# Edge counts read as five registers at once, early exponentials, and adjacency sums opened by their own first products

**Profiler page.** One profiled execution on the slowest core, in us unless ns is written; L12 is line 12 of the kernel. 1 busy time (PEld: TensorE's weight loads), 2 busy tenths in 40 slices (PEclk: granted clock), 3 DMA queues, 4 the chain that ended last, 5 costly groups with the idle time before them and its releaser, 6 DMA issues. The chain is left out here.

```text
span 957.3 us, 14571 instructions
## 1 busy us (share of the span) xinstructions
PE 888.3 (93%) x4781; PEld 685.5 (72%) x4781; DVE 682.7 (71%) x1145; ACT 498.0 (52%) x866; POOL 380.7 (40%) x326
## 2 busy tenths in 40 slices
PE   4999799999999999989999897999999999999980
PEld 3898588878877788768887786666666666666650
DVE  6966589966546768766778886587677677667675
ACT  2665289935445262452625235556656655655630
POOL 2002000086002650125511264576676676666540
PEclk9999999999999999999999999899999999999995
DMA  6433000242001420013201615699999999999868
GB/s 182 142 122 121 33 1 1 92 152 99 1 1 56 132 88 1 1 59 128 72 1 34 224 67 206 208 335 326 330 343 357 340 328 358 357 358 337 289 179 213
DMA packets 57164, 159.77 MB, mean 167 GB/s; under 512 B 13901, under 2 KB 21651, under 8 KB 48656
## 3 DMA queue, kind: packets, MB, share of 16 engines
q1 hardware_dynamic: 44725, 147.50, 44.6%
q0 software_dynamic: 12288, 11.36, 4.2%
q10 hardware_dynamic: 91, 0.13, 0.1%
HBM read 152.71 MB, written 25.58 MB: 186 GB/s over the span
## 5 line engine op out<-in xcount | busy, mean ns | idle before, releaser
L261 PE MATMUL ps<-split_operands 128*125 128x512 f32 (+5 forms) x690 | 266.7, 387 | 12.6 <-DVE split_operands L1346 4.4
L263 PE MATMUL ps<-split_operands 128*125 128x512 f32 (+5 forms) x690 | 260.8, 378 | 0.0
L262 PE MATMUL ps<-split_operands 128*125 128x512 f32 (+5 forms) x690 | 260.6, 378 | 0.0
L671 POOL DMA_INDIRECT yrow_scratch<-work,row_i x64 | 151.3, 2365 | 96.8 <-ACT work L1009 94.2
L261 PEld LDWEIGHTS ps<-split_operands 128*125 128x125 f32 (+3 forms) x690 | 129.7, 188 | 42.3 <-DVE split_operands L1346 5.1
L263 PEld LDWEIGHTS ps<-split_operands 128*125 128x125 f32 (+3 forms) x690 | 129.7, 188 | 26.5
L262 PEld LDWEIGHTS ps<-split_operands 128*125 128x125 f32 (+3 forms) x690 | 130.1, 189 | 23.6
L1571 DVE TENSOR_TENSOR gate_up_lo<-expert_weights,split_operands 128x2048 fp32r<-128x2048 f32 x64 | 146.1, 2282 | 0.5 <-ACT split_operands L991 0.5
L393 POOL TENSOR_TENSOR split_operands<-work,split_operands 128x512 fp32r<-128x512 f32 x66 | 84.0, 1302 | 144.0 <-ACT split_operands L375 135.1
L991 ACT ACTIVATE split_operands<-expert_weights 128x2048 fp32r<-128x2048 f32 x64 | 121.8, 1903 | 0.0
L2063 PE MATMUL ps<-expert_weights,work 128*117 128x512 f32 x256 | 120.3, 592 | 0.5 <-issue 0.5
(11 more groups left out here) (217 smaller groups left out, 1270.4 us busy)
## 6 DMA issues: line engine op xcount, KB each, us to landing
expert_weights<-experts_in SPq DMA_DIRECT2D x64, 1024.0 KB
expert_weights<-experts_in SPq DMA_DIRECT2D x64, 512.0 KB, 8.7
work<-w_in SPq DMA_DIRECT2D x12, 1024.0 KB, 5.1
yrow_scratch<-work SPq DMA_DIRECT2D x5, 1500.0 KB
split_operands<-yrow_scratch SPq DMA_DIRECT2D x4, 1120.0 KB
work<-cw_in SPq DMA_DIRECT2D x3, 1024.0 KB, 5.1
work<-rows_in SPq DMA_DIRECT2D x10, 256.0 KB, 5.2
work<-wmix_in SPq DMA_DIRECT2D x4, 512.0 KB, 5.3
```

What stands on the lines that cost most here:

```text
L261: pe.matmul(o, a[1], b[0], start=start, stop=False)
L262: pe.matmul(o, a[0], b[1], start=False, stop=False)
L263: return pe.matmul(o, a[0], b[0], start=False, stop=stop)
L671: pool.indirect_dma_start(yrow, bass.IndirectOffsetOnAxis(ap=row_i[:, e:e + 1], axis=0), OS[e % 4], None, bounds_check=last_row, oob_is_er ...
```

**Starting point.**

| what | value |
|---|---|
| time, median of 3 runs | 965.2 us (964.98 to 967.04) |
| the profiled execution's own time | 959.11 us |
| span of the profiled execution | 957.3 us |
| PE busy in the span | 888.3 us (93%) |
| DVE, ACT busy | 682.7 us (71%), 498.0 us (52%) |
| counting: PE's products, first and last start | 120.1 and 182.3 us, 875 of them |
| PE busy, 107 to 113 us | 3.37 of 6.00 us, granted clock 1.00 |
| PE busy, 113 to 120 us | 3.89 of 7.00 us, granted clock 0.76 |
| PE busy, 120 to 133 us | 12.59 of 13.00 us, granted clock 0.87 |
| PE busy, 133 to 145 us | 10.80 of 12.00 us, granted clock 1.00 |
| PE busy, 190 to 200 us | 10.00 of 10.00 us, granted clock 1.00 |

**Reference program.**

```python
# graph network, layer by layer (625 nodes, edges sorted by destination)
m = relu(x[src]) + EPS
z = m * t
e = exp(z - zmax[dst])
denom = segment_sum(e, dst, num_segments=N)
alpha = e / (denom[dst] + 1e-16)
agg = segment_sum(alpha * m, dst, num_segments=N)
h = agg + x
...
# attention
num = einsum('bhqr,bhrd->bhqd', phi_q, kv)
den = einsum('bhqr,bhr->bhq', phi_q, ksum) + EPS
out = num / den[..., None]
return out.reshape(b, s, d) @ Wp + bp
```

**Patch.** The registers are read by a helper that loads five values of a row of `lohi_i` by one call; the sums of the counts are formed from registers. ACT makes the first two exponentials between the attention's tiles 2 and 3 and their high parts after tile 3, into buffers of their own (`EE_first`), and loads its registers ahead of tile 4. DVE loads all its registers in its pass t = 4, none at t = 3, and does the third `mix_add` after the loop. PE's four products with zeros for each tile, which opened and closed the PSUM sums, are gone: the first and last real products carry `start` and `stop`, and the first and the last group now stand outside PE's loop. ACT's copy of the counts waits on the count of PE's products instead of on `adj_ps`.

```diff
--- before.py
+++ after.py
@@ -34,6 +34,7 @@
 CH = EDGES // T
 G = 5
 NG = CH // G
+MIN_GROUPS = 2
 E = 64
 F = 256
 TOPK = 6
@@ -169,6 +170,7 @@
         YY = [fg(9216 + 1024 * i, H, p=T) for i in range(2)]
         RR = fg(11264, 8 * T)
         EE = [fg(11264 + 512 * i, D, p=T) for i in range(2)]
+        EE_first = [fg(9728 + 1024 * i, D, p=T) for i in range(2)]
         EP = [fg(12288 + 512 * i, D, p=T) for i in range(2)]
         LN = fg(12288, D, p=T)
         LN2 = fg(12800, D, p=T)
@@ -399,15 +401,25 @@
             pe.wait_ge(S("weight_lo"), order[name] + 1)
 
 
-        def tile_values(q, j):
-
-            groups = q.value_load(lohi_i[0:1, 1, j:j + 1], min_val=1, max_val=NG - 1)
-            before = q.value_load(lohi_i[0:1, 2, j:j + 1], min_val=0, max_val=(NT - 1) * NG) if j else 0
+        def exp_at(L, s):
+
+            return EE_first[s] if not L and s < 2 else EE[s % 2]
+
+        def tile_values(engine):
+
+            bound = dict(engines=[engine])
+            _, groups = nc.values_load_multi_w_load_instructions(lohi_i[0:1, 1, :], min_val=MIN_GROUPS, max_val=NG - 1, **bound)
+            before = [0]
+            for n in groups[:-1]:
+                before.append(before[-1] + n + 1)
             return groups, before
 
-        def first_chunk(q, j):
-
-            return q.value_load(lohi_i[0:1, 0, j:j + 1], min_val=0, max_val=CH - 1)
+        def first_chunks(engine):
+
+            _, first = nc.values_load_multi_w_load_instructions(
+                lohi_i[0:1, 0, :], engines=[engine], min_val=0, max_val=CH - 1,
+                skip_runtime_bounds_check_because="clamped to 0 to CH - 1 by tile_ranges")
+            return first
 
         block = ctx.enter_context(nc.Block())
 
@@ -807,7 +819,7 @@
                 pq_scale(u)
                 pq_square(u - 1)
             pq_square(7)
-            for t in range(NT):
+            def attn_hi(t):
                 act.wait_ge(S("xt_tr"), NT + t + 1)
                 act.activation(OT[0][:, :, cut(t * T, T)], ps[:, t % 2, 0:KD * T].rearrange("p (k n) -> p k n", k=KD),
                                ACT.Copy).then_inc(S("xt_hi"), 1)
@@ -816,7 +828,7 @@
                 n = NT * L + s
                 if s >= 2:
                     act.wait_ge(S("e_lo"), n - 1)
-                act.activation(EE[s % 2], HN[:, s, :], ACT.Exp, scale=colp[0:T, cut(COL_S + 4 + L, 1)],
+                act.activation(exp_at(L, s), HN[:, s, :], ACT.Exp, scale=colp[0:T, cut(COL_S + 4 + L, 1)],
                                bias=zmx[:, NT + 2:NT + 3]).then_inc(S("exp"), 1)
 
             def weighted_hi(L, s):
@@ -825,10 +837,10 @@
 
             def exponential_hi(L, s):
                 act.wait_ge(S("exp"), NT * L + s + 1)
-                act.activation(EX[0][:, s, :], EE[s % 2], ACT.Copy).then_inc(S("e_hi"), 1)
+                act.activation(EX[0][:, s, :], exp_at(L, s), ACT.Copy).then_inc(S("e_hi"), 1)
 
             def adj_copy(j):
-                act.wait_ge(S("adj_ps"), j + 1)
+                act.wait_ge(S("one_hot_free"), (befores[j] + counts[j] + 1) * G + G)
                 if j >= 2:
                     act.wait_ge(S("adj_diff"), j - 1)
                 act.activation(cum[j % 2][:, 0:4, :], ps[0:T, 2 * (j % 2), 0:4 * (T + 1)].rearrange("p (s n) -> p s n", s=4),
@@ -839,14 +851,19 @@
                 act.wait_ge(S("adj_diff"), j + 1)
                 act.activation(AT_hi[:, :, cut(j * T, T)], adj[:, j % 2, :, :], ACT.Copy).then_inc(S("adj_hi"), 1)
 
+            for t in range(3):
+                attn_hi(t)
             act.wait_ge(S("zmax_neg"), 1)
-            act.wait_ge(S("ranges"), 1)
-            tiles = [tile_values(act, j) + (first_chunk(act, j),) for j in range(NT)]
+            for s in range(2):
+                exponential(0, s)
+            attn_hi(3)
             act.wait_ge(S("attn_ps"), NT)
             for s in range(2):
-                exponential(0, s)
-            for s in range(2):
                 exponential_hi(0, s)
+            act.wait_ge(S("ranges"), 1)
+            counts, befores = tile_values(mybir.EngineType.Activation)
+            firsts = first_chunks(mybir.EngineType.Activation)
+            attn_hi(4)
             for s in range(2):
                 weighted_hi(0, s)
 
@@ -861,7 +878,7 @@
                                    bias=dst_neg[:, bass.ds(lo + i, 1)]).then_inc(S("step"), 1)
 
             for j in range(NT):
-                groups, before, lo = tiles[j]
+                groups, before, lo = counts[j], befores[j], firsts[j]
                 destination_steps(before, lo, j)
                 if j >= 1:
                     adj_copy(j - 1)
@@ -1239,7 +1256,7 @@
                 v1(dve.tensor_tensor(lohi[:, 1, :], lohi[:, 1, :], lohi[:, 0, :], ALU.subtract))
                 v1(dve.tensor_tensor(gsteps, gsteps, lohi[:, 1, :].unsqueeze(2).to_broadcast([1, NT, NG]), ALU.is_lt))
                 v1(dve.tensor_reduce(lohi[:, 1, :], gsteps, axis=AX.X, op=ALU.add))
-                v1(dve.tensor_scalar(lohi[:, 1, :], lohi[:, 1, :], 1.0, None, ALU.max))
+                v1(dve.tensor_scalar(lohi[:, 1, :], lohi[:, 1, :], float(MIN_GROUPS), None, ALU.max))
                 for j in range(1, NT):
                     v1(dve.scalar_tensor_tensor(out=lohi[:, 2, j:j + 1], in0=lohi[:, 2, j - 1:j], scalar=1.0, in1=lohi[:, 1, j - 1:j],
                                                 op0=ALU.add, op1=ALU.add))
@@ -1251,7 +1268,7 @@
                 dve.wait_ge(S("exp"), n + 1)
                 if s >= 2:
                     dve.wait_ge(S("em_lo"), n - 1)
-                dve.tensor_tensor(EP[s % 2], EE[s % 2], HN[:, s, :], ALU.mult).then_inc(S("em"), 1)
+                dve.tensor_tensor(EP[s % 2], exp_at(L, s), HN[:, s, :], ALU.mult).then_inc(S("em"), 1)
 
             def weighted_lo(L, s):
                 dve.wait_ge(S("em_hi"), NT * L + s + 1)
@@ -1259,7 +1276,7 @@
 
             def exponential_lo(L, s):
                 dve.wait_ge(S("e_hi"), NT * L + s + 1)
-                dve.tensor_tensor(EX[1][:, s, :], EE[s % 2], f(EX[0][:, s, :]), ALU.subtract).then_inc(S("e_lo"), 1)
+                dve.tensor_tensor(EX[1][:, s, :], exp_at(L, s), f(EX[0][:, s, :]), ALU.subtract).then_inc(S("e_lo"), 1)
 
             def mix_add(t):
                 dve.wait_ge(S("mix_out_ps"), t + 1)
@@ -1286,15 +1303,14 @@
                     dve.wait_ge(S("xt_hi"), NT + t)
                     dve.tensor_tensor(OT[1][:, :, cut((t - 1) * T, T)], ps[:, (t - 1) % 2, 0:KD * T].rearrange("p (k n) -> p k n", k=KD),
                                       f(OT[0][:, :, cut((t - 1) * T, T)]), ALU.subtract).then_inc(S("xt_lo"), 1)
-                if 2 <= t < NT:
+                if 2 <= t < NT - 1:
                     mix_add(t - 2)
                 if t == 2:
                     zmax_neg(0)
                     tile_ranges()
-                    tiles = []
-                if 2 < t < NT:
-                    for j in (range(2) if t == 3 else range(2, NT)):
-                        tiles.append(tile_values(dve, j) + (first_chunk(dve, j),))
+                if t == NT - 1:
+                    counts, befores = tile_values(mybir.EngineType.DVE)
+                    firsts = first_chunks(mybir.EngineType.DVE)
 
 
             def adj_difference(j):
@@ -1316,6 +1332,7 @@
                     dve.tensor_scalar(one_hot_src[:, i, :], iota_h, srcf[:, bass.ds(lo + i, 1)], None,
                                       ALU.is_equal).then_inc(S("one_hot"), 1)
 
+            mix_add(NT - 3)
             for s in range(2):
                 exp_times_message(0, s)
                 exponential_lo(0, s)
@@ -1786,32 +1803,28 @@
 
             pe.wait_ge(S("ranges"), 1)
             pe.wait_ge(S("vector_consts"), 1)
-            parts = [(0, 4 * (T + 1)), (1, T + 1)]
-
-            def count(group):
+            counts, befores = tile_values(mybir.EngineType.PE)
+
+            def count(group, first=False, last_of_tile=False):
 
                 for i in range(G):
                     pe.wait_ge(S("one_hot"), group * G + i + 1)
                     pe.wait_ge(S("step"), group * G + i + 1)
                     for s in range(NT):
                         last = pe.matmul(ps[0:T, 2 * (j % 2) + s // 4, cut(s % 4 * (T + 1), T + 1)], one_hot_src[:, i, cut(s * T, T)],
-                                         step_dst[:, i, :], start=False, stop=False)
+                                         step_dst[:, i, :], start=first and not i and s % 4 == 0, stop=last_of_tile and i == G - 1 and s >= 3)
                     last.then_inc(S("one_hot_free"), 1)
 
             for j in range(NT):
-                groups, before = tile_values(pe, j)
+                groups, before = counts[j], befores[j]
                 if j >= 2:
                     pe.wait_ge(S("adj_sb"), j - 1)
                 elif j:
                     pe.wait_ge(S("mix_out_add"), NT)
-                for h, sn in parts:
```

(9 more changed lines are left out.)

**Predicted.** PE was taken to bound the kernel after the counting, leaving gains only ahead of layer 0's first product. 6 us before the counting plus 3 us at tile boundaries gave 965.2 - 9 = 956.2 us, range 951.5 to 961.5 us.

**Effect.** Run time went down by 1.3%.

| what | before | after |
|---|---|---|
| time, median of 6 executions each | 965.56 us (964.98 to 967.04) | 954.33 us (951.38 to 954.92) |
| ratio to before | | 0.9874, 95% interval 0.9859 to 0.989 |
| the profiled execution's own time, its span | 959.11 us, 957.3 us | 954.13 us, 952.3 us |
| PE busy in the span | 888.3 us (93%) | 885.2 us (93%) |

The kernel is 11.2 us faster by the medians, and 12.2 us (10.6 to 13.6) by the ratio. The two profiled executions are only 5.0 us apart; a paragraph further down shows where the other 6 us are.

A forecast was written before the change was run, and what follows sets the result against it.

The forecast's parts named there:

- Term 1: Before the counting: shorter register loads on DVE and ACT bring its first product 6 us earlier, at about 114 us.
- Term 2: At the counting's four tile boundaries: of some 1.7 us each in products with zeros and PE's register loads, 3 us return.
- The clock: PE's clock at the counting's start: may stay full after a shorter gap; counted as nothing, 2 us either way in range.
- The rival: In the counting's loops: register sums formed again, 0.08 us more in each of 175 chunks, 14 us, 970 us; slower 0.07.

**Why the prediction was right, and where a step of it missed.**

**The outcome and its cause.** The kernel became 11.2 us faster by the medians, 954.33 us (0.9874 of the time, 0.9859 to 0.989, which is 12.2 us), against a forecast of 9 us to 956.2 us. The main cause is that the counting of edges starts 7.4 us earlier, measured from the moment at which the register values are written: 13.4 us instead of 20.8 us. Register loads had stood between the attention and the counting, on DVE ahead of the low part that PE's last output product needs, and on ACT ahead of the first exponentials. With the loads changed alone, the counting started 15.1 us after that moment and the kernel was 5.9 us faster; with the exponentials moved alone, 17.4 us and 3.5 us faster; with both and nothing else, 13.4 us and 9.4 us faster (these three by their ratios to the kernel before; by the medians 7.4, 4.6 and 10.0 us). The two parts are worth less together at the counting's start (7.4 us) than one by one (5.7 and 3.4 us), which I read so: the exponentials' move hides loads that the other part has already made short. How much of it is the form of the loads and how much their place is settled in the trace alone. With fourteen single loads, each with its check, at the new places and all else as after, the counting started at 18.7 us, so 5.3 of the 7.4 us are the form and its checks; but a counting stretch of 59.1 us, shorter than the 60.0 us of the kernel after for a reason not traced, brought that kernel to 5.5 us gained at layer 0's first product, and its time was 9.3 us below before with an interval of 5.9 to 12.7 us (0.9869 to 0.9939), too wide to hold it apart from the kernel after.

**Term 1, the start of the counting: right in mechanism, sized too small.** The forecast was 6 us, from loads of 1 to 2 us on DVE and ACT and 5 to 6 us of small work on DVE behind its last low part. Measured was 7.4 us: the low part came 7.5 us after the register values were written instead of 12.0, and the small work behind it took 5.41 us instead of 8.40, as it no longer waits for ACT. The loads were the mis-sized part: DVE's two loads and the sums take 2.91 us, more than the 1 to 2 us assumed. PE was still busy with the output product before for most of that time and waited only 0.51 us; this wait was ended by DVE's third addition into the output (`mix_add`), which now stands behind the low part. The wait delayed nothing, as PE waited another 1.37 us before the counting. And the forecast left out that DVE's loads one pass earlier, 2.27 us, also go, so that all of DVE's last pass begins sooner: its first instruction came 2.67 us after the register values were written (102.21 less 99.54), not 5.02 us (104.30 less 99.28).

**Term 2, the boundaries between tiles: right in size, wrong in what makes it up.** The forecast was 3 us from the products with zeros and PE's register loads. The stretch from the counting's first product to layer 0's shrank by 2.5 us, from 62.5 to 60.0 us. But with the products with zeros put back into the kernel after, it was 60.2 us: they cost 0.2 us. (Removed alone from the kernel before, they shortened the stretch by 0.5 us, at a clock that was at half for 5.0 us of it against 3.4 us, and the kernel by 1.3 us, with an interval that holds no change.) I read this so: ACT and DVE, not PE, set the pace of the counting at full clock, with 0.31 us for a chunk (54.0 us for 175) against PE's 0.29 us (its products start 58 ns apart, five to a chunk), and PE's 0.9 us a tile fall for the most part into their time. With the exponentials moved alone PE still loads registers at each boundary, and the stretch is 61.5 us at full clock: 1.3 us more than the 60.2 us with the same products and the loads changed on all three engines. The kernel before, with the same counting on PE but its clock at half for 3.4 us, took 62.5 us, so the last 1.0 us is the clock. The Trainium skill, PSUM — Partial Sum Buffer, section "The four PSUM rules", says that the first product's flag makes it overwrite while the last one's flag has no observable effect; by that the closing products did no work on the sums at all, and no run here tests it further.

**The clock: the step that missed.** The prediction counted nothing for it, on the reasoning that a gap near 2 us would remain before the counting. The gap was 1.37 us. After PE's waits of 2.63 and 3.20 us, and again after the single 2.50 us of the kernel with the loads alone, the granted clock fell (0.76 of full between 113 and 120 us in both); after waits of 1.37 us and 0.81 us it stayed at 1.00. With the loads alone the stretch of the counting was 61.0 us, against 60.2 us at full clock and the same instructions on PE: 0.8 us for the clock there, and 1.0 us in the kernel before by the point above. So the term put at nothing measured about 1 us. At half clock PE's products of the counting start 107 ns apart, 0.53 us for a chunk, and PE is then slower than ACT and DVE. In the kernel before the clock fell already in the last output product: its products started 0.43 us apart at half clock and 0.23 us apart at full clock, some 1.3 us over the seven that were left. That fall delayed nothing, as PE then waited 3.20 us for the one-hots. The Trainium skill, TensorE: Matmul & The Clock Gate, section "Back-to-back issue gap", gives for a product of N columns taken by itself N / 1.2 ns at the lower level and N / 2.4 + 2.5 ns at the upper, 427 and 216 ns for 512 columns; the trace agrees at the lower level and shows some 15 ns more at the upper.

**The rival, which did not come about.** Slower was to come from sums of up to four registers being formed again inside the loops. The mean step and one-hot took 388 and 379 ns (387 and 381 ns before) and the counting became shorter, so nothing of the kind is seen.

**Why the profiles show 5.0 us and the times 11.2 us.** Up to the last transposes of the graph layers the two traces are 10.8 us apart (530.9 and 520.1 us), 11.0 us when counted from the moment at which the register values are written. Then the kernel after loses 5.8 us: 432.2 us from there to the end, against 426.4 us. The windows of the kernel before around the start of the experts (length, busy us and count of PE, PEld, DVE, ACT, POOL, then granted clock, DMA share, GB/s):

```profile
540.00:545.00 5.00, 2.14 (x14) 1.63 (x13) 4.79 (x9) 1.38 (x3) 2.55 (x6) 1.00 0.93 358
545.00:550.00 5.00, 5.00 (x49) 5.00 (x47) 3.76 (x18) 3.44 (x4) 0.00 (x0) 1.00 1.01 349
550.00:555.00 5.00, 5.00 (x29) 4.12 (x28) 3.26 (x15) 1.40 (x4) 2.37 (x2) 1.00 0.76 313
```

The same stretch of the program in the kernel after, some 10 us earlier:

```profile
530.00:535.00 5.00, 2.14 (x19) 1.76 (x17) 4.50 (x7) 1.49 (x3) 2.41 (x5) 1.00 1.00 400
535.00:540.00 5.00, 5.00 (x31) 5.00 (x30) 2.35 (x10) 3.19 (x4) 0.00 (x0) 0.58 1.00 336
540.00:545.00 5.00, 5.00 (x21) 4.60 (x22) 3.07 (x18) 0.00 (x0) 0.00 (x0) 0.50 0.63 261
545.00:550.00 5.00, 5.00 (x25) 4.03 (x24) 2.17 (x6) 1.46 (x5) 4.64 (x4) 0.89 0.02 7
```

PE was busy for the same 2.14 us of a 5 us window in both, and behind it the clock stayed at 1.00 in one execution and fell to 0.58 and 0.50 in the other. This is not the change's doing: of 31 further executions of the kernel before, 5 took 957.6 to 960.3 us at a mean clock of 0.976 to 0.979 and 26 took 963.7 to 968.5 us at 0.969 to 0.974, with none between. The profiled execution of the kernel before, 959.11 us, is of the rare kind, and all six timed ones were of the common kind. The ten executions of the kernel after show two at 948.41 and 951.38 us and eight at 952.9 to 956.8 us, less clearly apart; if these are the same two kinds, the gain by the means is 9.4 us within the rare one and 11.6 us within the common one. That it is the fall at the start of the experts that parts the two kinds is read from the eight traces, and argued for the executions without one.

The same happens on a smaller scale in the graph layers. The kernel before, around the start of a layer (columns as above):

```profile
410.00:415.00 5.00, 1.96 (x9) 1.44 (x8) 3.01 (x8) 2.58 (x4) 0.38 (x1) 0.87 0.86 261
415.00:420.00 5.00, 5.00 (x19) 3.95 (x18) 4.98 (x9) 5.00 (x10) 0.00 (x0) 0.79 0.01 2
```

The kernel after, at the same work:

```profile
400.00:405.00 5.00, 1.75 (x10) 1.26 (x9) 2.80 (x8) 2.07 (x4) 0.38 (x1) 1.00 0.74 262
405.00:410.00 5.00, 5.00 (x23) 3.72 (x21) 4.99 (x10) 5.00 (x9) 0.00 (x0) 1.00 0.01 4
```

PE waited 3.04 us there in the first and 3.25 us in the second. From layer 0's first product to the last transposes the three traces whose clock stayed at full took 347.1 to 347.2 us, the four with 3.4 us at half clock 348.2 to 348.6 us, and the one with 6.8 us at half clock 349.8 us. The kernel before is of the four and the first profile of the kernel after of the three, so 1.1 of the 11.0 us between these two traces are this fall and not the change; the second profile of the kernel after has the fall, and 9.6 us.

**What stays open.** 10.0 us are accounted for at layer 0's first product. The 1 to 2 us between that and the 11.2 and 12.4 us of the medians are of the size of these falls of the clock, but how often each came in the executions without a trace is not known.

**What to carry to other kernels.**

Look at how often an engine reads its registers, and at what stands behind the reads: changing them alone brought the counting 5.7 us forward, while taking out all products with zeros alone shortened it by 0.5 us. In the traces the form of the reads and their checks weigh more (5.3 of 7.4 us) than their new places, and work whose inputs are long ready belongs ahead of the loads, not behind them. Products removed from TensorE are worth only what the engines that feed it let through; here 0.9 us of products with zeros at each boundary cost 0.2 us in all once the loads were short. When a wait of TensorE is cut, add the clock that it kept low afterwards to the sum, and compare profiles up to a shared point of the program before comparing spans, as one fall of the clock elsewhere was worth half of this change.

**What the runs showed of the hardware that had not been expected.**

- A load of one value with its checks showed as about 0.5 us of idle time: 9 values in 4.39 us on DVE, 14 in 7.14 us on ACT. Two calls of five values with checks on one and the sums showed as 2.91 us on DVE, in four traces to within 0.01 us, and on ACT as 2.62 us behind a high part, and 1.98 us in the kernel after, behind two of them. So the idle time in front of an operation need not be all of what the loads took. Fourteen single loads in one place cost 8.25 us of idle time on DVE (0.59 us each), where 4.39 and 2.27 us were the same loads in two places, each behind a `mix_add`.
- The same gap of TensorE in front of the experts ended in a lower clock in one execution and not in the next: the fall was in five of the eight traces, those of the kernel after among them. From the last transposes of the graph layers to the end these five took 431.0 to 432.6 us, the other three 424.7 to 428.6 us, and the times of one kernel without a trace lie in two groups some 6 us apart.
- A fall of the clock can be free: with single loads on DVE and ACT the windows from 107 to 113 and from 113 to 120 us show 0.75 and 0.73, but the counting started right behind the output product, as DVE's one-hots came no sooner, and the stretch of the counting was the shortest of all, 59.1 us.
